# Attention: reciprocal sums brought to rows through a DRAM scratch instead of TensorE transposes

### What does this kernel compute?

```python
qh = q.transpose(0, 2, 1, 3).reshape(B, HKV, G, L, HD)   # 8 groups of 4 query heads, HD = 64
attn = jnp.einsum('bkgqd,bkld->bkgql', qh, kh) * SCALE
attn = jnp.where(causal[None, None], attn, -jnp.inf)
p = jax.nn.softmax(attn, axis=-1)                        # exp(s - max) / sum
out = jnp.einsum('bkgql,bkld->bkgqd', p, vh)
out = out.reshape(B, HQ, L, HD).transpose(0, 2, 1, 3).reshape(B, L, HQ * HD)
return out @ Wo.T
```

### Which lines change?

The four transposes and ScalarE's copy go. SyncE now waits for the reciprocals of step m, stores them turned into a DRAM scratch (512 elements, each by itself), waits for that store, and loads the row of 512 back to all 128 partitions. `rec_rows` has two buffers instead of one; the multiply waits for the load's semaphore, and the product with V waits for the multiply of the step before it, as bank 7 is no longer filled by the transposes. The weight loads of the next group, before in a loop of their own on SyncE, now stand between these transfers, at the steps of tile 0 and tile 1.

```diff
@@ -68,6 +68,7 @@
         self.causal16 = sb("causal16", [P, P], BF16)
         self.consts = sb("consts", [P, 256])
         self.ln_cols = sb("ln_cols", [P, 2, DK])
+        self.rec_dram = nc.dram_tensor("rec_turned", (2, G, P), F32).ap()
         self.psum = ctx.enter_context(nc.psum_tensor("banks", [P, 8, 512], F32))
 
     def sb(self, name, shape, dt=F32, ctx=None):
@@ -248,17 +249,17 @@
     banks = c.psum
     s_of = lambda h: banks[:, 2 * (h % 2):2 * (h % 2) + 2, :].rearrange("p b n -> p (b n)")
     pt = [banks[:, 4, :], banks[:, 5, :]]
-    shared, o_ps, rec_ps = banks[:, 6, :], banks[:, 7, :], banks[:, 7, :]
+    shared, o_ps = banks[:, 6, :], banks[:, 7, :]
     names = ["at_proj", "at_rope", "at_vhi", "at_vcopy", "at_split", "at_qt", "at_qtev", "at_kt", "at_ktev",
-             "at_rt", "at_rtev", "at_s", "at_max", "at_exp", "at_t0", "at_t1", "at_phi0", "at_phi1", "at_plo",
+             "at_rt", "at_rows", "at_s", "at_max", "at_exp", "at_t0", "at_t1", "at_phi0", "at_phi1", "at_plo",
              "at_pv", "at_norm", "at_op", "at_add", "at_rec", "at_sum", "at_hi", "at_ohi", "at_olo"]
-    (proj_done, rope_done, v_hi_done, v_copied, split_done, qt_done, qt_evac, kt_done, kt_evac, rt_done, rt_evac,
+    (proj_done, rope_done, v_hi_done, v_copied, split_done, qt_done, qt_evac, kt_done, kt_evac, rt_done, rows_done,
      s_done, max_done, exp_done, t0_done, t1_done, phi0_done, phi1_done, plo_done, pv_done, norm_done, op_done,
      add_done, rec_done, sum_done, hi_done, ohi_done, olo_done) = (c.sem(x) for x in names)
     per_step = {s: 1 for s in (proj_done, rope_done, v_hi_done, v_copied, split_done, qt_done, qt_evac, kt_done,
-                               kt_evac, rt_done, rt_evac, norm_done, op_done, add_done, rec_done, sum_done, pv_done, ohi_done, olo_done)}
+                               kt_evac, norm_done, op_done, add_done, rec_done, sum_done, pv_done, ohi_done, olo_done)}
     per_step.update({s: 4 for s in (s_done, max_done, exp_done, t0_done, phi0_done)})
-    per_step[hi_done] = 2
+    per_step.update({hi_done: 2, rt_done: 16, rows_done: 16})
     wqkv, wo, rope = w.parts[0], w.parts[1], w.rope
     PASSES = ((0, 0), (0, 1), (1, 0))
 
@@ -279,7 +280,7 @@
         nmax = sb("nmax", [P, 4])
         sums = sb("sums", [P, 2, G])
         rec = sb("rec", [P, 2, G])
-        rec_rows = sb("rec_rows", [P, G * P])
+        rec_rows = [sb(f"rec_rows{i}", [P, G * P]) for i in range(2)]
         oT = sb("oT", [P, G, P])
         oT_parts = [sb(f"oT_{part}", [P, G, P], F32R) for part in ("hi", "lo")]
 
@@ -407,16 +408,6 @@
                                 ins = pe.transpose(shared[:, q * P:(q + 1) * P],
                                                    qk[(n + 1) % 2][:, 4 + q, :].bitcast(F32), c.ident[:, :])
                             ins.then_inc(kt_done, 1)
-                        if h == 2 and real(n - 1, it):
-
-                            m = n - 1
-                            pe.wait_ge(rec_done, at(rec_done, m, 1, it))
-                            if real(m - 1, it):
-                                pe.wait_ge(norm_done, at(norm_done, m - 1, 1, it))
-                            for q in range(G):
-                                ins = pe.transpose(rec_ps[:, q * P:(q + 1) * P],
-                                                   rec[:, m % 2, q:q + 1].broadcast_to([P, P]), c.ident[:, :])
-                            ins.then_inc(rt_done, 1)
                         if h == 3 and real(n - 2, it):
                             m = n - 2
                             if real(n + 1, it):
@@ -438,7 +429,8 @@
                             if h == 3:
                                 pe.wait_ge(plo_done, at_lo(m, 3, int(last >= 4), it))
                                 pe.wait_ge(v_copied, at(v_copied, m, 1, it))
-                                pe.wait_ge(rt_evac, at(rt_evac, m, 1, it))
+                                if real(m - 1, it):
+                                    pe.wait_ge(norm_done, at(norm_done, m - 1, 1, it))
                             for j in range(half) if h == 3 else range(half, last + 1):
                                 pe.matmul(o_ps, V[:, j, 1:3, :].rearrange("p a d -> p (a d)"),
                                           pT_hi[m % 2][:, j, :, :].rearrange("p h n -> p (h n)"),
@@ -502,11 +494,6 @@
                             a.wait_ge(kt_done, at(kt_done, m, 1, it))
                             a.activation(kT[group(m) % 2][:, :, tile(m) * P:(tile(m) + 1) * P],
                                          shared[:, 0:2 * P].rearrange("p (a n) -> p a n", a=2), ACT.Copy).then_inc(kt_evac, 1)
-                        if h == 2 and real(n - 1, it):
-                            a.wait_ge(rt_done, at(rt_done, n - 1, 1, it))
-                            if real(n - 2, it):
-                                a.wait_ge(norm_done, at(norm_done, n - 2, 1, it))
-                            a.activation(rec_rows[:, :], rec_ps, ACT.Copy).then_inc(rt_evac, 1)
                 spans(a, step)
 
             @block.vector
@@ -560,11 +547,11 @@
                             v.reciprocal(rec[:, m % 2, :], sums[:, m % 2, :]).then_inc(rec_done, 1)
                         if h == 0 and real(n - 2, it):
                             m = n - 2
-                            v.wait_ge(rt_evac, at(rt_evac, m, 1, it))
+                            v.wait_ge(rows_done, at(rows_done, m, 16, it))
                             v.wait_ge(pv_done, at(pv_done, m, 1, it))
                             if real(m - 1, it):
                                 v.wait_ge(olo_done, at(olo_done, m - 1, 1, it))
-                            v.tensor_tensor(oT[:, :, :].rearrange("p h n -> p (h n)"), o_ps, rec_rows[:, :],
+                            v.tensor_tensor(oT[:, :, :].rearrange("p h n -> p (h n)"), o_ps, rec_rows[m % 2][:, :],
                                             ALU.mult).then_inc(norm_done, 1)
                         if h == 3 and real(n - 2, it):
                             m = n - 2
@@ -574,11 +561,27 @@
 
             @block.sync
             def _(sp):
-
-                with sp.Fori(0, HKV - 1, 1) as it:
+                def step(n, it):
+                    if real(n - 1, it):
+                        m = n - 1
+                        turned_rec = c.rec_dram[m % 2]
+                        sp.wait_ge(rec_done, at(rec_done, m, 1, it))
+                        if real(m - 1, it):
+                            sp.wait_ge(rows_done, at(rows_done, m - 1, 16, it))
+                        sp.dma_start(turned_rec.rearrange("h q -> q h"), rec[:, m % 2, :],
+                                     allow_slow_non_contiguous=True).then_inc(rt_done, 16)
+                        sp.wait_ge(rt_done, at(rt_done, m, 16, it))
+                        if real(m - 2, it):
+                            sp.wait_ge(norm_done, at(norm_done, m - 2, 1, it))
+                        sp.dma_start(rec_rows[m % 2][:, :],
+                                     turned_rec.rearrange("h q -> (h q)").partition_broadcast(P)).then_inc(rows_done, 16)
                     for part in range(2):
-                        sp.wait_ge(w.lo_done[part], count(w.lo_done[part], 1, (it, 1)))
-                        w.load(sp, part, bass.ds(it * P + P, P))
+                        if real(n, it) and tile(n) == part and group(n) + 1 < HKV:
+                            g = group(n)
+                            sp.wait_ge(w.lo_done[part], w.at(w.lo_done[part], g, 1, it))
+                            w.load(sp, part, slice((g + 1) * P, (g + 2) * P))
+                for n in range(-2, STEPS + 2):
+                    step(n, None)
 
             @block.gpsimd
             def _(g):
```

### What did one profiled run look like?

How to read it: one execution, slowest core, us unless ns; L and a number is a source line. 1 busy time by engine, 2 the same in 40 slices (tenths; PEclk the granted TensorE clock), 3 DMA queues, 4 the chain that set the end, 5 groups by cost and what they waited for, 6 DMA issues and landing times. The chain is left out here.

```text
span 3345.9 us, 56200 instructions
## 1 busy us (share of the span) xinstructions
PE 2988.4 (89%) x18450; PEld 2468.2 (74%) x18450; DVE 2210.2 (66%) x4564; ACT 1765.1 (53%) x3989; POOL 1241.3 (37%) x1399
## 2 busy tenths in 40 slices
PE   5799689999999889979999999977999999997998
PEld 3466477777777778867777777766777777776887
DVE  5554467676777656666767777766767767774666
ACT  3222166666666533326666666655656656663333
POOL 1565344344444212224444344324344444431221
PEclk9676599999999989979999999997999999997999
DMA  1000000000000011100000000000000000001110
GB/s 45 1 1 0 29 12 12 13 6 13 12 7 1 5 53 47 47 29 12 12 13 12 7 12 7 1 18 17 12 13 12 8 13 12 1 1 38 48 47 32
DMA packets 16243, 57.07 MB, mean 17 GB/s; under 512 B 2016, under 2 KB 4960, under 8 KB 15968
## 3 DMA queue, kind: packets, MB, share of 16 engines
q1 hardware_dynamic: 15968, 53.59, 4.8%
HBM read 52.54 MB, written 1.05 MB: 16 GB/s over the span
## 5 line engine op out<-in xcount | busy, mean ns | idle before, releaser
L467 ACT ACTIVATE pT_hi<-banks 128x384 fp32r<-128x384 f32 (+3 forms) x768 | 360.5, 469 | 762.4 <-PE banks L363 760.4
L595 POOL TENSOR_TENSOR oT_lo<-oT,oT_hi 128x512 fp32r<-128x512 f32 x192 | 245.7, 1280 | 1283.7 <-ACT oT_hi L490 1283.7
L526 DVE TENSOR_TENSOR pT_lo<-banks,pT_hi 128x384 fp32r<-128x384 f32 (+3 forms) x768 | 401.4, 523 | 473.3 <-ACT pT_hi L467 467.7
L363 PE MATMUL banks<-ident,prob 128*128 128x128 f32 x3456 | 528.2, 280 | 136.7 <-ACT prob L477 84.7
L375 PE MATMUL banks<-kT,qT 128*128 128x512 f32 (+3 forms) x2304 | 606.6, 372 | 1.7 <-ACT kT L503 1.7
L363 PEld LDWEIGHTS banks<-ident,prob 128*128 128x128 f32 x3456 | 393.2, 141 | 281.0 <-DVE pT_lo L526 84.9
L537 DVE TENSOR_REDUCE nmax<-banks 128x1 f32<-128x768 f32 (+7 forms) x768 | 574.5, 748 | 25.2 <-PE banks L378 20.8
L477 ACT ACTIVATE prob<-banks,nmax 128x768 f32<-128x768 f32 (+7 forms) x768 | 573.6, 747 | 3.9 <-DVE nmax L537 3.9
L375 PEld LDWEIGHTS banks<-kT,qT 128*128 128x128 f32 x2304 | 384.0, 194 | 40.3 <-issue 2.8
L443 PE MATMUL banks<-pT_hi,v 128*128 128x512 f32 x864 | 342.5, 396 | 0.3 <-ACT rec_rows L509 0.2
L446 PE MATMUL banks<-pT_lo,v 128*128 128x512 f32 x864 | 341.7, 395 | 0.0
(11 more groups left out here) (195 smaller groups left out, 6689.8 us busy)
## 6 DMA issues: line engine op xcount, KB each, us to landing
w_raw<-in_experts SPq DMA_DIRECT2D x32, 768.0 KB, 4.3
wo_raw<-in_ffn_wo SPq DMA_DIRECT2D x16, 512.0 KB, 3.3
wqkv_raw<-in_ffn_wqkv SPq DMA_DIRECT2D x16, 384.0 KB, 3.1
wo_raw<-in_attn_wo SPq DMA_DIRECT2D x8, 512.0 KB, 3.3
wqkv_raw<-in_attn_wqkv SPq DMA_DIRECT2D x8, 384.0 KB, 3.1
mb_w_in<-in_w_in SPq DMA_DIRECT2D x1, 1344.0 KB, 7.7
x_res<-in_x SPq DMA_DIRECT2D x1, 1024.0 KB, 5.4
rope<-in_ffn_rope SPq DMA_DIRECT2D x2, 512.0 KB, 3.8
```

What stands on the lines that cost most here:

```text
L363: ins = pe.transpose(pt[bank][:, j * P:(j + 1) * P], prob[i2][:, jj * P:(jj + 1) * P], c.ident[:, :])
L467: a.activation(pT_hi[n2 % 2][:, 0:tiles, h2, :], turned(bank, tiles), ACT.Copy).then_inc(phi0_done, 1)
L526: v.tensor_tensor(pT_lo[n2 % 2][:, 0:tiles, h2, :], turned(bank, tiles), pT_hi[n2 % 2][:, 0:tiles, h2, :].bitcast(F32), ALU.subtract).then ...
L595: g.tensor_tensor(oT_parts[1][:, :, :], oT[:, :, :], oT_parts[0][:, :, :].bitcast(F32), ALU.subtract).then_inc(olo_done, 1)
```

### How fast was the old version?

| | us |
|---|---|
| Time, median of three runs (3327.6 to 3348.33) | 3332.74 |
| Span of the profiled execution | 3345.9 |
| TensorE matmuls busy in that span | 2988.4 (89%) |
| VectorE busy | 2210.2 (66%) |
| ScalarE busy | 1765.1 (53%) |
| GpSimd busy | 1241.3 (37%) |
| TensorE busy, 950 to 1050 us (attention) | 94.48 of 100 |
| VectorE and ScalarE busy there | 71.28 and 62.47 |

### What happened to the run time?

Slower: a run takes 22.4% more time than it did.

The changed kernel takes 4085.52 us against 3330.17 us of the kernel before in the same comparison: 1.2241 times as long, with a 95% interval of 1.2197 to 1.2286. That is 755 us more, where 35 us less had been forecast.

A forecast was written before the change was run, and what follows sets the result against it. The prediction held that a loop over engines, not TensorE alone, paces the attention heads. Saving 0.18 us a step in 192 steps, 35 us, with the added transfers nearly always in time, gave 3298 us, range 3255 to 3390.

The forecast's parts named there:

- the wrong row: Added store of 512 single elements: the kernel's final store, 1,024 KB landing in 4.5 us, was taken as its bound.
- the pair: Added store and 256 KB load, one behind the other: at most about 7.6 us and some tenths for SyncE, likelier 6.5.
- The window of 9.1 us: From the reciprocal's end at 645.10 to the normalising multiply at 654.19: 9.1 us, so rows arrive in time nearly always.
- a 384 KB load at 3.1 us: Added 256 KB load of the rows to all partitions: bounded by a 384 KB load that landed in 3.1 us.
- The other side: Single elements land slowly: pair 10.5 us, VectorE stands still 1.4 us a step, about 3600 us; slower by over 1%: 0.20.
- The gain that was forecast: Attention steps without four transposes and ScalarE's copy: 0.1 to 0.3 us a step, 0.18 as the middle, 35 us.
- The first half of the argument: Probabilities' transposes: TensorE alone would give 84 us, but it idles 0.31 us for the exponential, so freed time only lengthens waiting.
- The second half: ScalarE's 0.63 us copy stands before the next high part; part should count in steps with six to eight tiles.

### Why was the prediction wrong?

**The main cause.** The kernel became 755 us slower because the store of 512 reciprocals writes 4-byte elements one by one, side by side in 2 KB of DRAM, and SyncE has to wait 8.2 us for it. With the load behind it the rows come too late, and VectorE, in order, stands still 3.84 us a step (736.7 us in 192 steps) in front of the normalising multiply; in the kernel before it stood still 77.3 us there in all. The store alone decides it. With the store left out and the load brought from an input, the kernel took 3333.94 us. With that same load, the 512 single elements written 512 bytes apart were waited for 1.5 us and the kernel took 3344.87 us; written side by side they were waited for 9.1 us and it took 4166.5 us (one execution of each). The same 2 KB as 128 runs of 16 bytes, read back from the scratch and with the multiply left as it was, were waited for 1.3 us, and the kernel took 3343.41 us.

**The step that failed: the store was bounded by the wrong row.** The prediction took the kernel's final store, 1,024 KB in 4.5 us, as an upper bound for the store of 512 elements, and with a load of 3.1 us it put the pair at 7.6 us at most, inside the 9.1 us from the reciprocal to the multiply. That row writes runs of 1 KB; its bytes were no bound. Nothing in the trace before wrote single elements to DRAM, so the row could not carry the sum. Measured, the pair took 13.1 us in the step from 937 to 952 us, and VectorE waited for the rows in 187 of 192 steps, where they had been forecast to be in time nearly always. The window of 9.1 us itself was well chosen: over the 192 steps of the trace before its median is 9.1 us, and it is below 7.6 us in seven. The Trainium skill, in "DMA: Bandwidth & Descriptors" under "Rules for kernel authors", says that a strided last dimension lowers to one descriptor per element and should be rearranged to be contiguous. The trace agrees on the number: packets under 512 bytes rise from 2,016 to 106,465 in the profile, by about 512 for each of 192 stores and 16 small ones for each added transfer. On the time a count alone is not enough, since the same number of packets far apart landed in 1.8 us. The same page of the Trainium skill, in "Anatomy of one DMA — SWDGE (gpsimd) path", puts the fixed cost of a transfer that GpSimd issues at about 2.0 us. The stores here were issued by SyncE, for which that section gives no figure: 1.4 and 1.8 us to landing are near it, a wait of 8.2 us is not.

**The load was undersized too.** It was bounded by a 384 KB load at 3.1 us. Reading the row back from the scratch took 4.7 us, and 4.1 us with the 16-byte runs, but 3.2 to 3.6 us from an input that nobody had just written. By itself this cost nothing: the 4.1 us load stood in a kernel at 1.0025 times the time before.

**The other side was named rightly and priced too low.** The prediction's strongest contrary case was just this one: single elements land slowly, VectorE stands still in order, and the loop with it. It was priced at 10.5 us for the pair and 1.4 us a step, about 3600 us. The rule that it used, the pair less the 9.1 us between the reciprocal and the multiply, would have given 4.0 us a step with the measured pair of 13.1 us, and the loss of 755 us is 3.9 us a step. So the mechanism of this case was right, and the pair was the term that was too small.

**The gain that was forecast is not there.** The prediction held that at most 84 us could go and that some 35 us would, through ScalarE's copy in the steps of six to eight tiles. With the transposes and the copy gone and no transfer in their place, the kernel took 3331.81 us, 0.999 times the time before (0.9963 to 1.0016). TensorE's busy time did fall, from 2988.4 to 2897.2 us. But its idle time in front of the probabilities' transposes rose from 136.7 to 218.3 us, by 82 of the 91 us that were freed. The first half of the argument held: TensorE is 94% busy (950 to 1050 us), yet at that place it only waits longer, mostly for the exponential. The second half, that ScalarE's share would count, did not: ScalarE's busy time fell by 81 us (1765.1 to 1684.2), and its wait for those same transposes rose by 69 us (760.4 to 829.8).

**A small loss of its own: the order of the elements.** Where the scratch was laid out query by query and the multiply read it with a step of four, the kernel was 1.4% slower than before (1.0094 to 1.0183). With the step taken out (which leaves the values in another order) it was at 1.0025: the multiply fell from 1.08 to 0.69 us.

**What stays open.** In the two profiled executions the span grew by 741 us and the idle time in front of the multiply by 660 us. No run takes the rest apart. TensorE's lower clock, shown below, probably has a part in it: VectorE's waits for the output projection grew by 99 us (85.1 to 184.5), and the changed kernel's 17,682 matmuls were busy 3185.9 us, where the same number took 2897.2 us in the kernel without transfers. How far apart single elements must lie, and what holds neighbours up, was not tried. Elements that lie side by side come from different partitions; the 16-byte runs do so too, but they are both longer and fewer, and no run shows which of the two helps.

### What carries over to other kernels?

Price a transfer by the runs that it writes and where they land, and look for a row of that same form; a large transfer's time is no bound for a tiny one of single elements. Before taking work off a busy engine, see what it waits for right behind that work, for the freed time may only lengthen that wait. If a transfer must turn a small tile, keep its writes in runs, and see what the reader pays for the order.

### What did the runs show of the hardware?

SyncE waited 8.2 and 9.1 us for 512 single 4-byte writes side by side in 2 KB of DRAM, 1.5 us for the same number 512 bytes apart, and 1.3 us for 128 runs of 16 bytes side by side. A row read back to 128 partitions just after it was written landed in 4.1 to 5.1 us, a row of an input in 3.2 to 3.6 us (medians of the runs). VectorE's multiply of 128x512 took 1.08 us with one operand in steps of four elements and 0.69 us without.

After a stall in front of the transposes of the probabilities, which ended at 936.23 us, TensorE ran at the lower of its two clocks. Two windows of the changed kernel (us, busy of each engine, granted clock, DMA share, GB/s):

```profile
936.00:938.00 2.00, 1.77 (x8) 1.40 (x8) 1.56 (x5) 1.07 (x3) 1.69 (x2) 0.50 0.00 0
943.40:948.00 4.60, 4.60 (x25) 3.83 (x24) 2.46 (x7) 1.05 (x3) 0.00 (x0) 1.00 0.05 4
```

Behind an idle time of 2.97 us the granted clock was 0.50, which is 1.2 GHz; in the window from 943.40 us, after TensorE had been at work again, it was 1.00, 2.4 GHz. Over the whole span the mean of a transpose of the probabilities rose from 280 to 313 ns, so the stall on VectorE shows up as dearer TensorE work as well.
